# Top layers in seven visits of one result block, three VectorE row sums per visit, a denser GpSimd share in the last chunk

## The edit

The top layers are cut into seven groups of one 128-row result block each (four of layer 1, two of layer 2, one of layer 3), with a weight load of their own each; a layer-1 group is computed in two halves of 256 samples, since the last block of inputs holds 64 rows stored twice. `VECTOR_RING` goes from 2 to 3: three row steps ahead of each of the seven visits are summed by VectorE. In the last chunk GpSimd sums every second of the remaining row steps, not every fourth. Tiles 4 and 5 of the gathered rows get a buffer of their own (`more_fields`), and the ring of the others has three places, not four. The diff also brings in a second order of steps (`kind` 1, with rows `XS` and a swapped hub), which `KIND = (0, 0, 0, 0)` leaves unused.

```diff
+KEPT = 6
+KIND = (0, 0, 0, 0)
-VECTOR_RING = 2
+VECTOR_RING = 3
-POOL_EVERY = 4
+POOL_EVERY = (4, 4, 4, 2)
-GRING = 4
+GRING = 3
-TOP_GROUPS = M1 // 2 + M2 // 2 + 1
+TOP_GROUPS = M1 + M2 + 1
-TOPS = [(1, 0), (1, 2), (2, 0), (3, 0)]
+TOPS = [(1, m) for m in range(M1)] + [(2, m) for m in range(M2)] + [(3, 0)]
...
-    others = [x for x in rows if x >= POOL_FROM and x not in on_vector]
-    on_pool = set(others[POOL_EVERY - 1::POOL_EVERY])
+    on_pool = set()
+    for c, every in enumerate(POOL_EVERY):
+        others = [x for x in rows if x >= POOL_FROM and x // N == c and x not in on_vector]
+        on_pool.update(others[every - 1::every])
...
-                if t >= FT:
+                if t >= KEPT:
...
+        more_fields = sb("more_fields", [P, 2, SUB, len(MORE) * DIM])
...
-        w12s = sb("w12s", [P, 2, W12_BLOCKS, P])
+        w12s = sb("w12s", [P, 2, ZG, P])
...
+            def load_w12(x):
+                c, group = divmod(x, TOP_GROUPS - 1)
+                if group < M1:
+                    act.dma_start(w12s[:, x % 2, :, :], w1[KIND[c], group, :, :, :]).then_inc(w12_loaded[x % 2], 16)
+                else:
+                    act.dma_start(w12s[:, x % 2, 0:M1, :], w2[group - M1, :, :, :]).then_inc(w12_loaded[x % 2], 16)
...
             def copy_top(c, group, o):
...
+                act.wait_ge(top_ready, c * TOP_GROUPS + group + 1)
                 if layer < 3:
...
+                    to, bias = (h1, b1s) if layer == 1 else (h2, b2s)
+                    to = to[:, m, :]
+                    if layer == 1 and not KIND[c]:
+                        to = to.rearrange("p (h s) -> p h s", h=2)
+                        acc = u[:, BUFFER[o], :, 0:CB // 2]
+                    nc.scalar.activation(to, acc, ACT.Relu, bias=bias[:, m:m + 1]).then_inc(top_copied, 1)
+                    next_load = c * (TOP_GROUPS - 1) + group + 2
+                    if next_load < CHUNKS * (TOP_GROUPS - 1):
+                        load_w12(next_load)
...
             def top_group(c, group, b):
...
-                    for m in (0, 1):
-                        for q in range(FULL):
-                            if first + m == 0:
-                                pe.wait_ge(z_copied, Z_COPY[(c, ROW_BLOCK, 0) if q >= ROW_BLOCK else
-                                                            (c, q // 2, len(parts(c)) - 1)])
-                            last = nc.tensor.matmul(u[:, b, m, :], w12s[:, x % 2, m * FULL + q, :], z_blocks(c, q)[:, 0, :],
-                                                    start=(first == 0 and q == 0), stop=(first > 0 and q == FULL - 1))
...
+                    for q in range(ZG):
+                        if m == 0:
+                            pe.wait_ge(z_copied, Z_COPY[(c, ROW_BLOCK + (q - ROW_BLOCK) // 2 * 2, 0) if q >= ROW_BLOCK else
+                                                        (c, q // 2, len(parts(c)) - 1)])
...
+                        for h in (0, 1):
+
+                            half = slice(h * DIM, (h + 1) * DIM) if q == ZG - 1 else slice(0, P)
+                            at = slice(h * CB // 2, (h + 1) * CB // 2)
+                            last = nc.tensor.matmul(u[:, b, h, 0:CB // 2], w12s[half, x % 2, q, :],
+                                                    z_blocks(c, q)[half, 0, at], start=(q == 0), stop=(q == ZG - 1))
                 elif layer == 2:
-
-
-                    for m, q in ((0, 0), (1, 0), (0, 1), (1, 1), (1, 2), (0, 2), (0, 3), (1, 3)):
...
+                    for q in range(M1):
+                        if m == 0:
+                            pe.wait_ge(top_copied, c * TOP_GROUPS + q + 1)
+                        last = nc.tensor.matmul(u[:, b, 0, :], w12s[:, x % 2, q, :], h1[:, q, :],
                                                 start=(q == 0), stop=(q == M1 - 1))
```

More of the change, by code:

```diff
@@ L18 @@
 FF = 2 * FT
+KEPT = 6
+MORE = range(2 * FT, 2 * KEPT)
+FIRST_X = 30
+XS = range(FIRST_X, FIRST_X + (T - 2 * FT) // 2)
+KIND = (0, 0, 0, 0)
 ROW_REST = 4
@@ L96, in field, with make_columns @@
 def field(t, half):
-    return 2 * HUB + 1 - half if t == SWAP else 2 * t + half
-def make_columns():
+    return 2 * HUB_OF[t] + 1 - half if t in HUB_OF else 2 * t + half
+def make_columns(kind):
+    hub, swap = HUBS[0], SWAPS[0]
     columns = []
-    for t in range(HUB + 1, T):
-        new = [("col", k, t) for k in range(HUB + 1, t)]
+    for t in range(hub + 1, T):
+        new = [("col", k, t) for k in range(hub + 1, t) if kind == 0 or t < 2 * FT or k not in (KEPT, KEPT + 1)]
         if t % 4 == 3:
@@ L115, in make_columns @@
             s = t - 3
-            own = s == HUB
-            halves = [("half", s, s + 1 if own else HUB, HUB), ("half", s + 2, SWAP, SWAP)]
+            own = s == hub
+            halves = [("half", s, s + 1, s + 1 if own else hub, hub), ("half", s + 2, s + 3, swap, swap)]
             low = [(s + 2, s + 1), (s + 3, s + 3)] if own else [(s + 1, s), (s + 2, s + 1), (s + 3, s + 3)]
             high = [(s + 1, s + 2), (s + 2, s + 3)] if own else [(s, s), (s + 1, s + 2), (s + 2, s + 3)]
-            hubs = [("hub",) + x + y for x, y in zip(low, high)]
+            hubs = [("hub",) + x + y + (hub,) for x, y in zip(low, high)]
             new = new[:first] + halves + hubs + new[first:]
         columns += new
+    if kind:
+        columns = [x[:1] + tuple(ROLES.get(t, t) for t in x[1:]) for x in columns]
     return columns
 def banks_of(step):
-    return (step[1], step[1] + 1) if step[0] == "half" else (HUB, HUB) if step[0] == "hub" else (step[2], step[2])
+    return step[1:3] if step[0] == "half" else (step[5], step[5]) if step[0] == "hub" else (step[2], step[2])
 def moving(step, h, e):
     if step[0] == "half":
-        return step[1] + h if h != e else step[2 + h]
+        return step[1 + h] if h != e else step[3 + h]
     return step[1 + 2 * h + e] if step[0] == "hub" else step[1]
@@ L147 @@
 AGAINST = {0: range(FF), 1: [f % FT for f in range(FF)]}
+for j, x in enumerate(XS):
+    a, b = 2 * FT + 2 * j, 2 * FT + 2 * j + 1
+    RUNS[x] = tuple(((2 * a + h, 0, len(MORE)), (2 * b + h, len(MORE), FF)) for h in (0, 1))
+    AGAINST[x] = [*MORE, *MORE]
 ROW_TILES = list(range(FT, T)) + [0, 1]
+ALL_ROWS = ROW_TILES + list(XS)
 def runs_of(t):
@@ L173, in tiles_used, with make_row_steps, make_whole @@
     tiles = {*banks_of(step), *(moving(step, h, e) for h in (0, 1) for e in (0, 1))}
[L174 to L179, removed]
-PARTS = 2
[L183 to L189, removed]
+    return sorted({HUB_OF.get(t, t) for t in tiles})
+def make_row_steps(kind):
+    tiles = [1, 0]
+    for t in range(FT, T):
+        tiles.append(t)
+        if kind and t > 2 * FT and t % 2:
+            tiles.append(XS[(t - 2 * FT) // 2])
+    return [("row", t, s) for t in tiles for s in range(SUB)]
+COLUMN_STEPS = [make_columns(kind) for kind in (0, 1)]
+ROW_STEPS = [make_row_steps(kind) for kind in (0, 1)]
+N_COLUMNS = [len(x) for x in COLUMN_STEPS]
+PARTS = 2
+def make_whole(kind):
+    steps, rows = [], list(ROW_STEPS[kind])
+    count = len(rows)
+    every = (N_COLUMNS[kind] - ROW_REST) / count
+    for m, step in enumerate(COLUMN_STEPS[kind]):
+        while rows and m >= (count - len(rows)) * every:
+            assert max(tiles_used(rows[0])) <= max(max(tiles_used(x)) for x in COLUMN_STEPS[kind][:m + 1])
             steps.append(rows.pop(0))
@@ L202, in make_first @@
     for q in range(PARTS):
-        twos = [("two", *COLUMN_STEPS[m:m + 2], q) for m in range(0, N_COLUMNS, 2)]
-        rows = [("row", x[1], q * SUB // PARTS + x[2] // PARTS) for x in ROW_STEPS if x[2] % PARTS == 0]
+        twos = [("two", *COLUMN_STEPS[0][m:m + 2], q) for m in range(0, N_COLUMNS[0], 2)]
+        rows = [("row", x[1], q * SUB // PARTS + x[2] // PARTS) for x in ROW_STEPS[0] if x[2] % PARTS == 0]
         mixed = []
@@ L224, in spread @@
     return out
-WHOLE = make_whole()
 FIRST = make_first()
-N = len(WHOLE)
-assert len(FIRST) == N
-STEPS = [FIRST] + [WHOLE] * (CHUNKS - 1)
+N = len(FIRST)
+STEPS = [FIRST] + [make_whole(kind) for kind in KIND[1:]]
+assert all(len(x) == N for x in STEPS)
 COLUMNS = [[n for n, s in enumerate(steps) if s[0] != "row"] for steps in STEPS]
 ROWS = [[n for n, s in enumerate(steps) if s[0] == "row"] for steps in STEPS]
-assert all(len(x) == N_COLUMNS for x in COLUMNS)
+COLUMN_COUNT = [N_COLUMNS[kind] for kind in KIND]
+assert [len(x) for x in COLUMNS] == COLUMN_COUNT
+COLUMNS_BEFORE = [sum(COLUMN_COUNT[:c]) for c in range(CHUNKS)]
 GROUPS = 2
@@ L276, with given_slot @@
 STREAMS = stream(CHUNKS - 1, 0) + 1
-WSLOTS = N_COLUMNS // SLOT
-assert WSLOTS * SLOT == N_COLUMNS
+assert all(count % SLOT == 0 for count in N_COLUMNS)
+STREAM_KINDS = [KIND[c] for c in range(CHUNKS) for _ in parts(c)]
+SLOTS = [(kind, x) for kind in STREAM_KINDS for x in range(N_COLUMNS[kind] // SLOT)]
+FIRST_SLOT = [sum(N_COLUMNS[kind] // SLOT for kind in STREAM_KINDS[:x]) for x in range(STREAMS)]
+def given_slot(x):
+    kind, at = SLOTS[x]
```

(105 more changed lines are left out.)

148 lines of the change are left out of this document (62 added, 86 removed).

## What the kernel has to compute

```python
# BATCH 2048, 40 fields, 64 numbers per embedding, 780 pairs of fields, all float32
e = jnp.stack([tbl_0[ids[:, 0]], ..., tbl_39[ids[:, 39]]], axis=1)   # 2048 x 40 x 64
i_idx, j_idx = np.triu_indices(40, k=1)
viW = jnp.einsum('bpd,pde->bpe', e[:, i_idx, :], W)                  # W: 780 x 64 x 64
z = jnp.einsum('bpe,bpe->bp', viW, e[:, j_idx, :])                   # 2048 x 780
h = jnp.concatenate([z, dense_ctx], axis=1)                          # 2048 x 796
h = jnp.maximum(h @ W_top1 + b_top1, 0.0)                            # 796 x 512
h = jnp.maximum(h @ W_top2 + b_top2, 0.0)                            # 512 x 256
y = h @ W_top3                                                       # 256 x 1
```

## Where the time went without the edit

| | |
|---|---|
| median time, 3 runs | 1140.37 us |
| profiled execution, its time | 1141.11 us |
| profiled execution, its span | 1139.3 us |
| TensorE matmul busy | 1111.6 us (98%) |
| VectorE busy | 958.4 us (84%) |
| ScalarE busy | 861.2 us (76%) |
| GpSimd busy | 737.2 us (65%) |
| mean granted TensorE clock | 0.994 |

### Profiler output for the unedited kernel

One profiled execution on the slowest core, in us unless ns is written; L12 is line 12 of the kernel. 1 busy time (PEld: TensorE's weight loads), 2 busy tenths in 40 slices (PEclk: granted clock), 3 DMA queues, 4 the chain that ended last, 5 costly groups with the idle time before them and its releaser, 6 DMA issues.

```text
span 1139.3 us, 52519 instructions
## 1 busy us (share of the span) xinstructions
PE 1111.6 (98%) x21300; PEld 513.8 (45%) x21300; DVE 958.4 (84%) x841; ACT 861.2 (76%) x6611; POOL 737.2 (65%) x891
## 2 busy tenths in 40 slices
PE   8799999999999999999999999999999999999999
PEld 4357676566643333333465333333355333333333
DVE  6889999999758699999877868999985878999970
ACT  2966668999949479999875655698983756699971
POOL 7766777777767447878878755787787656422310
PEclk9889999999999999999999999999999999999999
DMA  6444444544322232222222322222222223222000
GB/s 186 132 137 132 127 121 131 139 129 133 82 65 74 86 96 78 85 71 77 78 71 59 87 84 83 78 81 77 72 76 65 72 83 94 61 59 65 21 2 19
DMA packets 60957, 98.80 MB, mean 87 GB/s; under 512 B 17061, under 2 KB 17077, under 8 KB 60714
## 3 DMA queue, kind: packets, MB, share of 16 engines
q1 hardware_dynamic: 35876, 65.08, 18.6%
q0 software_dynamic: 20224, 20.75, 8.7%
q10 hardware_dynamic: 4614, 9.61, 2.6%
HBM read 95.37 MB, written 0.01 MB: 84 GB/s over the span
## 4 chain that ended last, share of the span: by engine, by line
PE 78%; ACT 6%; POOL 5%; DVE 4%; issue 4%; DMA 2%; DVEq 0%; POOLq 0%
PE u L1176 31%; PE u L1162 18%; PE zacc L1190 15%; PE u L1232 7%; ACT row_prod L920 6%; POOL gathered L807 4%; PE u L1105 3%; PE u L1249 2%; DVE prod L1060 2%; DMA gathered<-tbl,index 2%; DVE row_prod L1029 1%; PE u L1220 1%; POOL first_fields L807 1%; DVE row_sums L1070 1%; PE u L1208 0%
## 5 line engine op out<-in xcount | busy, mean ns | idle before, releaser
L920 ACT ACTIVATE row_prod<-row_prod 128x64 f32<-128x64 f32 x3248 | 776.5, 243 | 54.3 <-DVE row_prod L1029 53.6
L1060 DVE TENSOR_TENSOR prod<-u,emb 128x1024 f32<-128x1024 f32 x496 | 587.6, 1215 | 79.0 <-PE u L1176 77.9
L807 POOL DMA_INDIRECT gathered<-tbl,index x512 | 484.9, 947 | 207.2 <-issue 120.1
L920 ACT ACTIVATION_READ_ACCUMULATOR row_prod<-row_prod 128x1 f32 x3248 | 616.4, 190 | 0.0
L1176 PE MATMUL u<-emb,weights 64*32 64x512 f32 (+1 forms) x9760 | 523.2, 507 | 3.9 <-DVE prod L1060 1.9
L1162 PE MATMUL u<-row_weights,emb 64*32 64x512 f32 (+5 forms) x5632 | 334.8, 518 | 7.1 <-ACT emb L874 2.2
L1176 PEld LDWEIGHTS u<-emb,weights 64*32 64x32 f32 x9760 | 204.1, 107 | 235.4 <-issue 114.0
L1029 DVE TENSOR_TENSOR row_prod<-u,first_fields 128x1024 f32<-128x1024 f32 x203 | 246.5, 1214 | 44.4 <-PE u L1162 43.9
L1190 PE MATMUL zacc<-prod,band 64*32 64x512 f32 (+1 forms) x4960 | 277.6, 504 | 0.5 <-DVE prod L1060 0.5
L828 POOL TENSOR_TENSOR row_prod_p<-row_prod_p 128x512 f32<-128x512 f32 (+4 forms) x210 | 128.6, 612 | 101.9 <-DVE row_prod_p L1029 88.2
L1162 PEld LDWEIGHTS u<-row_weights,emb 64*32 64x32 f32 x5632 | 114.5, 107 | 146.3 <-issue 49.3
(11 more groups left out here) (41 smaller groups left out, 183.6 us busy)
## 6 DMA issues: line engine op xcount, KB each, us to landing
weights<-w_pairs SPq DMA_DIRECT2D x155, 256.0 KB
row_weights<-w_rows SPq DMA_DIRECT2D x90, 256.0 KB
gathered<-tbl,index POOLq DMA_INDIRECT x512
w12s<-w_top ACTq DMA_DIRECT2D x8, 832.0 KB
w12s<-w_top ACTq DMA_DIRECT2D x4, 512.0 KB
first_fields<-tbl,index POOLq DMA_INDIRECT x120
h<-tbl SPq DMA_DIRECT2D x2, 224.0 KB
h<-tbl ACTq DMA_DIRECT2D x2, 224.0 KB
```

What stands on the lines that cost most here:

```text
L807: pool.indirect_dma_start(out=to, out_offset=None, in_=tables[2 * t + e], in_offset=bass.IndirectOffsetOnAxis(ap=index[:, col:col + 1].bit ...
L920: last = nc.scalar.activation(x, x, ACT.Copy, accum_out=row_sums[:, c % 2, s, q:q + 1])
L1060: nc.vector.tensor_tensor(result, products, x, ALU.mult).then_inc(prod_ready, 1)
```

## Measured

Run time went up by 1.4%.

The change made the kernel slower: 1155.96 us (median of 6 runs, 1154.83 to 1157.45) against 1140.37 us, ratio 1.0138 with a 95% interval of 1.0125 to 1.0151, or 15.6 us.

What follows compares the result with a forecast made beforehand. VectorE and TensorE were taken to limit the kernel in turns. About 4 us a chunk, 12 us for three chunks, less 2 to 4 us at the end, led to 1132 us, range 1121 to 1144.

Steps and rivals of the forecast that it cites:

- The ring: Ring of gathered rows: said only to drop from four places to three, two tiles kept elsewhere; no time given.
- Cheaper gaps at the visits: Layer-1 visits, twice a chunk: VectorE's idle time falls from about 7 us to about 1 us.
- The net of 4 us a chunk: Each chunk: about 4 us gained by TensorE's more even feed, 12 us for three chunks.
- VectorE terms: Per chunk: 17 us of gap removed, 4 left, about 3 saved elsewhere, 15.6 us of row sums added.
- Layer-1 groups: TensorE at layer-1 visits: a group of 26 short matmuls takes about 5.6 us, half the old visit.
- The wait for weights at the end: Kernel's end: every group waits for its own weight load with 5.6 us of cover, costing 2 to 4 us.
- The rival: 39 added VectorE sums cost 47 us, gaps return 40; GpSimd's share delays chunk 4's gathers: about 1146 us; slower 0.21.

## Afterwards

### Why the prediction was wrong

The main cause of the slower time is the ring of gathered rows, cut from four places to three. With the ring alone put back to four, the changed kernel took 1141.38 us, not 1155.96; with the ring alone cut to three, the kernel before took 1153.07 us, not 1140.98. In the first half of chunk 1 GpSimd then waits 10.4 us in one piece for a place, every gather behind it starts 11 us later (110.31 against 99.28 us), and TensorE waits 7.7 us in three pieces for their landings and, between the second and the third, works 4.4 us at a granted clock of 0.50, half of full speed: 10.4 us are lost between pair steps 74 and 84. Issuing two transposes, one of which frees the place, 9 steps sooner, with the ring still at three, brought 1148.85 us. So about half of the loss, 6 to 7 us, is shown to hang on when the place comes free, with the number of places and of bytes as it was; the rest is not taken apart as cleanly, since the early transposes cost TensorE a wait of 2.2 us of their own.

Point by point, the prediction said 1132 us, range 1121 to 1144:

- **The ring was passed over.** The prediction named it in half a sentence ("with two tiles kept elsewhere") and gave it no term. This is the step that failed, and it is 13.3 us (by the ratios 1.0138 and 1.0021) of the 15.6. Without it the time lies in the range, at 1141.38 us, but 0.21% above the kernel before and not below it: the forecast gain is absent too, and the next points say why. The count of places, 3 + 2, looks like more than 4, but the two kept places serve tiles 4 and 5 only; tiles 6 to 19 have three. With three places tile 19 waits for the place of tile 16 whether tiles 4 and 5 are kept elsewhere or not, and the loss is much the same: 12.9 us by the ratio in the old kernel, with none kept, 13.3 in the new one. The old profile showed the ring at its edge, with two waits of GpSimd for a transpose in the first half of chunk 1. The timeline of the kernel before:

```profile
76.26 0.95 POOL L807 DMA_INDIRECT gathered<-tbl,index  x1 [3.57 <-PE u L1105]
89.28 0.94 POOL L807 DMA_INDIRECT gathered<-tbl,index  x1 [3.32 <-PE u L1105]
```

- **Cheaper gaps at the visits: right in the mechanism, wrong in its worth.** The gap at a layer-1 visit was to fall from 7 to about 1 us; in a visit of the last chunk the trace shows 3.29 us, behind three row sums of 3.46 us together. VectorE's busy time in chunk 3 rose by 14.3 us and its gaps fell by 14.3 us, in the same 270.2 us. The windows of chunk 3, the kernel before and then the kernel after:

```profile
569.00:839.20 270.20, 269.23 (x4571) 112.14 (x4562) 233.80 (x206) 202.98 (x1562) 200.52 (x254) 1.00 0.28 78
```

```profile
578.20:848.40 270.20, 269.04 (x4627) 121.97 (x4618) 248.14 (x219) 169.16 (x1274) 189.34 (x234) 1.00 0.28 78
```

- **The net of 4 us a chunk "by TensorE's more even feed" had nothing behind it.** The prediction's own VectorE terms (17 us of gap removed, 4 left, 3 saved, 15.6 of row sums added) come to 0.4 us, and the 4 us were put on top. TensorE is busy 269 of 270.2 us in both. Even in a stretch between visits, where VectorE has no gap, TensorE starts its groups of 16 matmuls back to back, one every 0.86 us. The timeline of the kernel after:

```profile
887.82 1.06 PE L1219 MATMUL u<-emb,weights 64*32 64x512 f32 x16
888.67 1.06 PE L1233 MATMUL zacc<-prod,band 64*32 64x512 f32 x16
889.53 1.06 PE L1219 MATMUL u<-emb,weights 64*32 64x512 f32 x16
890.39 1.06 PE L1205 MATMUL u<-row_weights,emb 64*32 64x512 f32 x16
891.25 1.92 PE L1219 MATMUL u<-emb,weights 64*32 64x512 f32 x32
```

  From 887.82 to 898.12 us there are 12 such groups, 9 pair steps and 3 sums: 10.30 / 9 = 1.14 us per pair step, and VectorE needs 1.13 to 1.14 us per multiplication as well (892.98, 895.24, 896.37 us are starts in its timeline, for two, one and one of them). Two engines of equal pace: TensorE has no spare time in which to refill the two buffered products that a visit uses up, so a visit costs its TensorE time whether it is one long or two short. What a chunk then takes is TensorE's total work, and cutting the visits does not lower that. This is read from the traces; the third row sum per visit bears it out: with two sums per visit, not three, 25 us of VectorE work less moved the time by 1.8 us (1142.25 against 1140.45 us), and chunk 3 took 270.5 against 270.2 us.
- **Layer-1 groups cost more TensorE time, and that was mis-sized.** The prediction took 5.6 us for a group: 26 steps (24 short matmuls of 128 rows, and four of 64 rows that run two at a time) at half the time of a long one. At the end of the kernel four groups take 1141.84 - 1117.90 = 23.94 us, 6.0 each; before, the same work took 1128.67 - 1105.96 = 22.71 us. These 1.2 us are nearly all of the 1.3 us that the tail loses. The steps themselves are as predicted (26 x 0.216 = 5.6 us); the 0.4 us more per group are two changes between 128-row and 64-row matmuls, 0.2 us each, where four blocks now have eight and before had two (the last section has the starts). The timeline of TensorE in the kernel after, then before:

```profile
1117.90 24.01 PE L1274 MATMUL u<-z,w12s 128*128 128x256 f32 x112
1141.84 7.13 PE L1280 MATMUL u<-h,w12s 128*128 128x512 f32 x16
```

```profile
1105.96 10.46 PE L1232 MATMUL u<-z,w12s 128*128 128x512 f32 x24
1116.35 1.99 PE L1220 MATMUL u<-z,w12s 64*128 64x512 f32 x8
1118.27 10.57 PE L1232 MATMUL u<-z,w12s 128*128 128x512 f32 x24
1128.67 7.03 PE L1249 MATMUL u<-h,w12s 128*128 128x512 f32 x16
```

- **The wait for weights at the end, put at 2 to 4 us, did not occur.** The page after has a 448 KB load landing 3.1 us after its issue, against the 6.0 us of the group in between, and TensorE runs through the 112 matmuls without a gap:

```profile
w12s<-w_top ACTq DMA_DIRECT2D x16, 448.0 KB, 3.1
```

- **The rival was right on the side and wrong on the cause.** It gave 1146 us by the added VectorE sums running over and by GpSimd's double share in chunk 4. With the buffers back, the kernel took 1142.24 us with the old share and 1142.25 us with the double one, and 1.8 us less with one sum per visit fewer; the ring is in neither.

What stays open: chunk 4 loses 2.7 us where chunk 3 loses nothing, with either GpSimd share, and 1.6 us with two row sums per visit; TensorE's 1.2 us would explain about half, and this was not tried. The lead of 2.5 to 4.6 us that every later trace has over the trace of before at step 28 is there too in the old kernel with a ring of three, so it isn't the change's; it begins at one landing of 8.00 us at 51.72 us in the chain of before (5.70 us at 51.85 in that of after), and goes with the granted clock: between 50 and 70 us it stood at half for 6.8 us in the trace of before, for 3.4 us in the four traces that lead by 2.5 to 3.4 us, and not at all in the three that lead by 4.2 to 4.6 us. Why that landing was long was not tried.

### What to carry to other kernels

Before paying for a change with buffer space, look in the old trace for waits of the engine that fills those buffers, even short ones off the critical path: an engine that issues in order and waits once hands the delay to everything behind it, and the bill comes where the next consumer has least slack, here 20 us later. A buffer is held from its first write until its last read, and releasing it earlier (two transposes moved by 9 steps gave back 6 to 7 us) is an alternative to having one more. And when one engine is busy the whole span and another runs at the same pace between stalls, filling the second one's gaps is only free work, not time saved: count what it takes off the first.

### What the runs showed of the hardware

Narrow matmuls cost more than their share where the form of the tile changes. Within a layer-1 group the 128-row weight loads come every 0.22 us for 256 columns; at the change to 64-row matmuls and back the loads stand idle for 0.33 us. TensorE's weight loads in the kernel after (start, duration, count, idle before):

```profile
1122.22 0.62 PEld L1274 LDWEIGHTS u<-z,w12s 128*128 128x128 f32 x3
1123.17 0.30 PEld L1274 LDWEIGHTS u<-z,w12s 64*128 64x128 f32 x4 [0.33 <-issue]
1123.81 0.51 PEld L1274 LDWEIGHTS u<-z,w12s 128*128 128x128 f32 x3 [0.33 <-issue]
```

The four 64-row loads take 0.30 us together, and the next 128-row load starts 0.64 us after the first of them: 0.64 us for four matmuls of 256 columns, which at 0.22 us each would take 0.86 us one after another, so the two halves of the array do work side by side. The Trainium skill, page "TensorE: Matmul & The Clock Gate", section "Part 3: Packing small matmuls — row/col tiling", says that matmuls in different row groups run concurrently, and the trace agrees. But each change of form costs more than the pace of the long run. From the start of the last 128-row matmul (1122.87 us) to that of the second one behind the 64-row pairs (1124.13 us) are 1.26 us, for four steps (a matmul of 128 rows or a pair of 64) that at 0.216 us each would take 0.86: 0.40 us for two changes, 0.2 us each. In the kernel before, the same two changes cost 0.40 us as well (2.97 us for six steps of 0.429). The change meets two per block of results where the kernel before met one per two blocks: eight against two in the last four blocks, and 6 x 0.2 = 1.2 us is what they take longer.

Waits of TensorE cost more than their length here. After it had stood idle 1.47 and 3.15 us near 130 us, its granted clock was 0.50 over the 4.4 us from 131.6 us in the kernel after, while the clock is 1.00 there in the kernel with a ring of four, where TensorE does not wait.
